# Two-layer graph attention on 8 cores: sums copied and maximum taken at other points, a load on another queue, idle products ahead, and a split last sum

## The diff under test

- `w0b` and `a0s` are loaded on ScalarE's queue; SyncE no longer waits for `zeroed` between the two halves of `x`.
- After TensorE's start-up work, six 128x512 products with the identity go to PSUM bank 2; nobody reads them.
- `sums_out(p)` of ScalarE stands ahead of a pass's last cast instead of behind it; `pair_elu`, `pair_square`, `t_out` and `own_out` move by a cast or so; VectorE's second elu step and its normalization stand up to two tiles later.
- The early maximum's steps on VectorE move from tiles 20, 24, 25 and 31 of the last pass to 18, 22, 23 and 28, TensorE's part with them.
- The last pass's sums are copied ahead of the second half of the first tile's scaled values, and are transposed inside the first tile of layer 1 instead of inside the first two.
- The eight new heads in `accT` are added by VectorE in three halving steps, `x1` is added to that, and TensorE sums only the eight old ones.

```diff
+    AHEAD = 6
         @block.sync
             sp.dma_start(xs[:, 0:NT // 2, :], x[:, 0:NT // 2, :]).then_inc(ld_x[0], 16)
-            sp.wait_ge(zeroed, 1)
-            for t in range(2):
-                sp.dma_start(w0b[t * F:(t + 1) * F, t, 0:F], W0).then_inc(ld_w0, 16)
-            sp.dma_start(a0s[:, :], a0).then_inc(ld_w0, 16)
             sp.dma_start(xs[:, NT // 2:NT, :], x[:, NT // 2:NT, :]).then_inc(ld_x[1], 16)
...
         @block.scalar
+            act.wait_ge(zeroed, 1)
+            for t in range(2):
+                act.dma_start(w0b[t * F:(t + 1) * F, t, 0:F], W0).then_inc(ld_w0, 16)
+            act.dma_start(a0s[:, :], a0).then_inc(ld_w0, 16)
             act.wait_ge(w0T_ps, 1)
...
             for u in range(2 * PN, NU1):
                 p, g, half = (u // 2 - PN) // NG1, (u // 2 - PN) % NG1, u % 2
                 if half == 0:
-                    if p > 0 and g == 0:
-                        sums_out(p - 1)
-                        if p > 1:
-                            pair_hT(p - 2)
...
-                    if p == 2 and g == 5:
+                    if p == 2 and g == 7:
+                        own_out()
+                    if p == 2 and g == 4:
                         t_out(1)
-                    if p > 0 and g == 5:
-                        pair_elu(p - 1)
-                    if p > 0 and g == 6:
-                        pair_square(p - 1)
...
                 else:
...
-                    if p > 1 and g == 3:
+                    if p > 1 and g == 2:
                         t_out(2 * (p - 2))
-                    if p == 3 and g == 4:
+                    if p == 3 and g == 3:
                         t_out(3)
+                    if p > 0 and g == 4:
+                        pair_elu(p - 1)
+                    if p > 0 and g == 5:
+                        pair_square(p - 1)
                     if (p, g) in SQUARES_AT:
                         squares(SQUARES_AT[p, g])
-                    if p == 2 and g == 7:
-                        own_out()
+                    if p < NP - 1 and g == NG1 - 1:
+                        sums_out(p)
+                        if p > 0:
+                            pair_hT(p - 1)
                 cast(u)
 
-            pair_elu(NP - 2)
             pair_square(NP - 2)
...
                 rows(0, 4, H)
+                sums_out(NP - 1)
                 stage(0, 0, range(4, H))
                 mask(0, 2)
-                sums_out(NP - 1)
                 pair_hT(NP - 2)
...
         @block.vector
-            ELU_AT = {19: 0, 22: 1}
-            LN_AT = {22: (0,), 23: (1,), 26: (2,), 27: (3, 4, 5), 28: (6, 7, 8), 29: (9, 10, 11), 30: (12, 13, 14), 31: (15,)}
+            ELU_AT = {19: 0, 24: 1}
+            LN_AT = {24: (0,), 25: (1,), 27: (2,), 28: (3, 4, 5), 29: (6, 7, 8), 30: (9, 10, 11, 12, 13, 14), 31: (15,)}
...
-                    if p == NP - 1 and jt == 20:
+                    if p == NP - 1 and jt == 18:
                         dve.wait_ge(t_sb, EARLY)
...
-                    if p == NP - 1 and jt == 24:
+                    if p == NP - 1 and jt == 22:
                         dve.wait_ge(bmE_tr, 1)
...
-                    if p == NP - 1 and jt == 25:
+                    if p == NP - 1 and jt == 23:
                         link.after_all()
...
-                    if p == NP - 1 and jt == 31:
+                    if p == NP - 1 and jt == 28:
                         dve.wait_ge(bmE_ps, 1)
...
+                dve.wait_ge(new_s, 4)
+                link(nc.vector.tensor_tensor(accT[:, :, 0:4, :], accT[:, :, 0:4, :], accT[:, :, 4:H, :], ALU.add))
+                link(nc.vector.tensor_tensor(accT[:, :, 0:2, :], accT[:, :, 0:2, :], accT[:, :, 2:4, :], ALU.add))
+                link(nc.vector.tensor_tensor(res[:, :, :], accT[:, :, 0, :], accT[:, :, 1, :], ALU.add))
+                link(nc.vector.tensor_tensor(res[:, :, :], res[:, :, :], x1[:, :, :], ALU.add))
                 dve.wait_ge(total_ps, 1)
-                nc.vector.tensor_tensor(res[:, :, :], ps[:, 0, 0:IB * F].rearrange("p (b f) -> p b f", f=F), x1[:, :, :],
+                nc.vector.tensor_tensor(res[:, :, :], ps[:, 0, 0:IB * F].rearrange("p (b f) -> p b f", f=F), res[:, :, :],
                                         ALU.add).then_inc(fstep, 1)
...
         @block.tensor
             nc.tensor.transpose(ps[0:NT, 4, 0:P], wh[:, :, F], identF[:, :]).then_inc(srow_ps, 1)
+
+            for _ in range(AHEAD):
+                nc.tensor.matmul(ps[:, 2, :], identF[:, :], xs[:, 0:CH // F, :].rearrange("p t f -> p (t f)"), start=True,
+                                 stop=True)
...
-                    if p > 1 and jq in (2, 5):
-                        t_scores(2 * (p - 2) + jq // 5)
+                    if p > 1 and jq == 2:
+                        t_scores(2 * (p - 2))
+                    if p == 2 and jq == 5 or p == 3 and jq == 4:
+                        t_scores(2 * (p - 2) + 1)
...
-                    if p == NP - 1 and jq == 7:
+                    if p == NP - 1 and jq == 6:
                         pe.wait_ge(bmE_in, 1)
...
-                    if p == NP - 1 and jq == 10:
+                    if p == NP - 1 and jq == 8:
                         pe.wait_ge(bmE_rep, 1)
...
                         for Q in range(NQ):
                             ready(Q)
                             first(Q)
-                            if g == 0 and jt == 1:
-                                sums_T(NP - 1, 2 + Q)
+                            if g == 0 and jt == 0 and Q == 1:
+                                sums_T(NP - 1, 0)
+                                sums_T(NP - 1, 1)
                         for Q in range(NQ):
                             second(Q).then_inc(pe_quad, 1)
                             if g == 0 and jt == 0:
-                                sums_T(NP - 1, Q)
+                                sums_T(NP - 1, 2 + Q)
...
-                def total(a, h, first=False, last=False):
-
-                    return nc.tensor.matmul(ps[:, 0, 0:IB * F], identF[:, :], a[:, :, h, :], start=first, stop=last)
-
-                for m in range(2):
-                    pe.wait_ge(new_s, m + 1)
-                    for h in (2 * m, 2 * m + 1):
-                        total(accT, h, first=(h == 0))
+                def total(h):
+
+                    return nc.tensor.matmul(ps[:, 0, 0:IB * F], identF[:, :], O[:, :, h, :], start=(h == 0), stop=(h == H - 1))
+
                 pe.wait_ge(old_p, 1)
                 for h in range(OLD_P):
-                    total(O, h)
-                pe.wait_ge(new_s, 3)
-                for h in (4, 5):
-                    total(accT, h)
+                    total(h)
                 for h in range(OLD_P, H):
                     pe.wait_ge(old_s, (h - OLD_P + 1) * IB)
-                    total(O, h)
-                pe.wait_ge(new_s, 4)
-                total(accT, 6)
-                total(accT, 7, last=True).then_inc(total_ps, 1)
+                    last = total(h)
+                last.then_inc(total_ps, 1)
```

## What the kernel has to compute

```python
h = maximum(layernorm(x), 0)
# layer 0: one head, every row, masked by adj
Wh = h @ W
e = leaky_relu((Wh @ a_src)[:, None] + (Wh @ a_dst)[None, :], 0.2)
x = x + elu(softmax(where(adj > 0, e, -9e15), axis=1) @ Wh)

h = maximum(layernorm(x), 0)
# layer 1: 8 heads; the score depends on the edge's class k = clip(adj, 0, 7)
e = S1[i, k, head] + S2[j, k, head]
attn = softmax(where(adj >= 0, leaky_relu(e, 0.2), 0), axis=1)
x = x + concat_heads(attn @ V) @ Pw + Pb
```

## Baseline

| | value |
|---|---|
| median of 3 runs | 632.76 us |
| the profiled execution's own time | 634.54 us |
| its span on the slowest core (core 6) | 632.5 us |
| spans of the 8 cores | 629.6 to 632.5 us |
| granted TensorE clock, mean of each core | 0.978 to 0.989 |
| PE busy | 597.0 us (94%) |
| DVE busy | 564.3 us (89%) |
| ACT busy | 436.6 us (69%) |
| chain that ended last, by engine | PE 58%, DMA 18%, DVE 12%, ACT 5%, issue 5% |
| chain by line, largest | PE L1506 32%, PE L1513 17%, DMA `raw<-in_adj` 15%, DVE L870 5% |

### Profiler output for the unedited kernel

The page is one execution under the profiler, slowest core; times in us unless marked ns, Lnnn a source line. Parts: engine busy times, 40 slices in busy tenths (PEclk is TensorE's granted clock), DMA queues, the critical chain, the costliest instruction groups (busy, mean ns, idle before and its releaser), DMA issues.

```text
span 632.5 us, 9658 instructions; the slowest of 8 cores (629.6 to 632.5 us)
## 1 busy us (share of the span) xinstructions
PE 597.0 (94%) x3574; PEld 203.9 (32%) x3574; DVE 564.3 (89%) x863; ACT 436.6 (69%) x949; POOL 3.0 (0%) x7
## 2 busy tenths in 40 slices
PE   5599979989899997999999999999999999999997
PEld 4335313224233322332332223333332233332236
DVE  6798776899889898799999999999999999999943
ACT  4786989678677655764668966864956888666513
POOL 0000000000000000000000000000000000000001
PEclk9699989999999999799999999999999999999999
DMA  8999999999999944000000200000000000000000
GB/s 236 326 326 287 340 339 338 306 342 343 299 344 339 311 143 133 1 2 2 0 1 33 103 1 1 1 1 1 2 1 1 2 0 2 1 1 2 1 1 13
DMA packets 11766, 77.86 MB, mean 123 GB/s; under 512 B 2137, under 2 KB 2169, under 8 KB 3138
## 3 DMA queue, kind: packets, MB, share of 16 engines
q1 hardware_dynamic: 11714, 77.18, 37.4%
HBM read 76.88 MB, written 0.29 MB: 122 GB/s over the span
## 4 chain that ended last, share of the span: by engine, by line
PE 58%; DMA 18%; DVE 12%; ACT 5%; issue 5%; SPq 1%; DVEq 0%; ACTq 0%
PE ps L1506 32%; PE ps L1513 17%; DMA raw<-in_adj 15%; DVE T L870 5%; PE ps L1313 3%; ACT pos L385 2%; DMA layer_row_scores<-srow 2%; DVE T L1001 2%; PE ps L1550 2%; PE ps L1323 1%; DVE T0s L1001 1%; PE ps L1584 1%; DMA xs<-in_x 1%; ACT R L609 1%; DVE stat L785 1%
## 5 line engine op out<-in xcount | busy, mean ns | idle before, releaser
L1001 DVE SCALAR_TENSOR_TENSOR T<-R,th,M 128x512 f32<-128x512 f32 x336 | 226.8, 742 | 0.3 <-ACT M L623 0.2
L870 DVE SCALAR_TENSOR_TENSOR T<-r,th,pos 128x1024 f32<-128x1024 f32 x128 | 158.2, 1276 | 18.8 <-PE ps L1323 7.1
L633 ACT ACTIVATE Ws<-h,bt 128x64 f32<-128x64 f32 x512 | 130.9, 336 | 56.9 <-PE ps L1513 29.0
L1506 PE MATMUL ps<-T,Ws 128*64 128x512 f32 x672 | 151.3, 596 | 0.1
L385 ACT ACTIVATE pos<-raw 128x2048 bf16<-128x2048 int32 x64 | 121.2, 1908 | 42.4 <-DMA raw<-in_adj 33.2
L1313 PE MATMUL ps<-T,wh 128*64 128x512 f32 x512 | 123.1, 613 | 6.0 <-DVE T L870 5.9
L1001 DVE SCALAR_TENSOR_TENSOR T0s<-R,th,M 128x512 f32<-128x512 f32 x176 | 120.2, 742 | 5.2 <-PE ps L1513 3.3
L1506 PE MATMUL ps<-T0s,Ws 128*64 128x512 f32 x352 | 82.3, 608 | 4.6 <-ACT A0s L512 4.1
L1513 PE MATMUL ps<-T,bt 128*32 128x512 f32 x672 | 80.0, 596 | 1.4 <-DVE T L1001 1.4
L1506 PEld LDWEIGHTS ps<-T,Ws 128*64 128x64 f32 x672 | 46.0, 137 | 99.7 <-issue 92.6
L1323 PE MATMUL ps<-T,d0e 128*32 128x512 f32 x512 | 66.2, 615 | 7.0 <-ACT A0s L512 4.3
(11 more groups left out here) (217 smaller groups left out, 298.1 us busy)
## 6 DMA issues: line engine op xcount, KB each, us to landing
raw<-in_adj SPq DMA_DIRECT2D x64, 1024.0 KB, 19.3
R<-row_scores SPq DMA_DIRECT2D x3, 2048.0 KB, 9.6
r<-layer_row_scores SPq DMA_DIRECT2D x3, 512.0 KB, 22.2
xs<-in_x SPq DMA_DIRECT2D x2, 512.0 KB, 4.8
A0s<-in_qkv SPq DMA_DIRECT2D x1, 390.0 KB
bt<-in_a SPq DMA_DIRECT2D x1, 256.0 KB
row_scores<-sT SPq DMA_DIRECT2D x1, 144.0 KB
bt<-in_Pw SPq DMA_DIRECT2D x1, 128.0 KB
```

The lines of the kernel that those rows point to most:

```text
L633: w = nc.scalar.activation(Ws[:, u, h, :], h0[:, jt, :], ACT.Copy, scale=dd[:, jt, S * H + h:S * H + h + 1])
L870: nc.vector.scalar_tensor_tensor(out=T0[:, num % TS, :], in0=r0[:, p % 2, :], scalar=th0[:, jt:jt + 1], in1=pos[:, (p * NG1 + jt // UJ) % ...
L1001: p = nc.vector.scalar_tensor_tensor(out=T[u][:, h, :], in0=R[g % 2][:, h, :], scalar=th[:, jt, S * H + h:S * H + h + 1], in1=M[:, u, :], ...
L1506: last = nc.tensor.matmul(ps[p0:p0 + F, 3 * Q + hh // 2, :], Ws[:, u, h, :], T[u][:, h, :], start=(jt == j0), stop=(jt == j1 - 1))
```

## Timing with the edit

| | before | after |
|---|---|---|
| median of the timed runs (4 each) | 632.82 us | 622.69 us (621.89 to 623.03) |
| the profiled execution's own time | 634.54 us | 621.89 us |
| its span on the slowest core | 632.5 us | 620.1 us |
| first tile of layer 0 on VectorE (median of 8 cores) | 24.7 us | 28.7 us |
| end of layer 0's last tile on VectorE (median) | 241.8 us | 237.4 us |

What follows compares the result with a forecast made beforehand. TensorE was taken to bound the kernel from about 299 us on, its products there unchanged, so gains lie before or behind: 3.0 + 4.5 + 1.0 + 1.5 = 10.0 us, giving 622.8 us, range 619.3 to 626.5.

Steps and rivals of the forecast that it cites:

- The end: Behind the last projection: TensorE sums O's 16 products while VectorE adds beside it; last add starts 3.0 us sooner.
- The passage into layer 1: Where layer 0 passes into layer 1: VectorE's waits of 1.9 and 3.5 us shrink, up to 5.4 us, counted 4.5.
- The start: Layer 0's start: VectorE's 2.0 us wait for x's second half shrinks, as three small loads leave its way; about 1 us.
- The ends of the passes: Layer 0's pass ends: of TensorE's 4.3 us wait for copied sums, 1.5 us may reach the end.
- the six idle products: Gap before TensorE's first tile: the products fall into it and were counted as nothing.
- The rival that would have made it slower: Three pass ends: ScalarE, waiting for TensorE, holds back casts and adj's ring, some 4 us each, 635 us; slower: chance 0.03.

## Review

### Why the prediction came out right, and where its terms were wrong

The forecast was 622.8 us, made of 3.0 us at the end, 4.5 us where layer 0 passes into layer 1, 1.0 us at the start and 1.5 us at the ends of layer 0's passes; 622.69 us were measured. The first two terms were right in kind and too small; of the last two the times show nothing, and something that the sum did not hold was needed for the second.

**The main cause.** Three parts of the change make the whole gain. The kernel before with only these three, the early maximum's steps at earlier tiles, the eight new heads added by VectorE, and the moved steps of elu and normalization, took 623.49 us against 634.3 us, a ratio of 0.9835 (0.9813 to 0.9857); the whole change on the same chip took 623.71 us, 0.9847 (0.9817 to 0.9878). Of that gain 3.3 us lie at the end and 5.2 to 6.3 us where layer 0 passes into layer 1; the rest, 1.2 to 2.3 us by subtraction, lies in layer 0.

**The end (3.0 us forecast): right.** The sum over heads by TensorE alone took 6.9 us of the chain, the last thing in the kernel but for one add and the store. Split between the engines it runs as 16 products in 3.62 us beside four adds in 1.23, 0.69, 0.42 and 0.42 us. From the first product of the last projection to the store's issue the time fell from 11.24 to 7.95 us, by 3.3 us on every core. (The forecast's own numbers put the end of VectorE's adds at 625.6 us and not at 625.8; the last add hangs on TensorE's sum, so its 3.0 us stand.)

**The passage into layer 1 (4.5 us forecast): the right stretch, more than forecast, and one of its two reasons enough.** From the last tile of layer 0 to the last projection the time fell from between 374.8 and 376.0 us to 369.65 us, by 5.2 to 6.3 us. The forecast added two waits of VectorE, 1.9 us for the exponentials of the rows and 3.5 us for the last pass's transposed sums, as if each needed its own remedy. But both hung on ScalarE, which stood idle 10.05 us for the early maximum and then had the tables, exponentials, scaled values and a mask to make before it copied the sums. And the sum was too small twice: of the 5.4 us of waits 0.9 us were taken off because TensorE must follow, and it followed without a loss; and VectorE's four small steps for the maximum, 0.8 us behind the last tile, were not counted. On the slowest core VectorE began layer 1 2.06 us sooner after its last tile and was spared waits of 0.56 and 3.52 us, 6.1 of the 6.3 us there. With the copies of the last sums put back late the passage stayed at 369.65 us and the time at 623.67 us: the early maximum alone clears ScalarE's list. With the maximum put back late, and the copies early, the passage took 372.4 us and the kernel 627.16 us. The difference to before, 2.4 to 3.6 us, is VectorE's wait for the transposed sums, 2.4 to 3.5 us before and gone there. So the early copies have a worth only where the maximum is late; the two remedies are not to be added.

**What the sum left out: the early maximum needs the moved steps of elu.** The early maximum and the new end alone gave only 4.6 us (630.02 us against 634.58 us), though passage and end were as short as in the changed kernel: layer 0 ended 4.2 us later than before. VectorE takes its steps in order, and the maximum's step then stood behind elu's second step, which waited 2.11 us for ScalarE, and behind a step of the normalization. TensorE waited 5.70 us for the maximum at a product of 8 columns, and came back at the lower of its two clocks (full is 2.4 GHz, the lower level 1.2 GHz): 8 products in 1.94 us instead of 1.06, the 16 behind them in 5.12 us instead of 3.65, a mean granted clock of 0.86 over 25 us. The Trainium skill, "TensorE: Matmul & The Clock Gate", section "Part 1: The HAM clock gate", says that the engine's default is the throttled state and that activity lifts it; the trace agrees, with 5.12 against 3.65 us for the same 16 products. With the elu steps two tiles later, and ScalarE's part of them a cast sooner, the wait was 1.86 us, the clock 1.00 on that core (0.93 on three of the eight), layer 0 ended at 239.0 instead of 246.0 us, and the time was 623.49 us. With the elu steps alone put back to their old places in the changed kernel it took 7.1 us more (630.76 against 623.71 us on the same chip), and layer 0 ended at 246.7 us. The forecast named them nowhere: it priced the maximum by what it released, not by what had to be ready for it sooner.

**The start (1.0 us forecast): wrong twice.** VectorE did come to the second half of `x` 0.7 us sooner (median of the cores), but the small load of `a0`, issued 0.2 us sooner on ScalarE's queue, landed 10.3 us after its issue instead of 3.8, and the first tile began at 28.7 instead of 24.7 us (medians of the cores). This loss did not matter either: with this load and `W0`'s back on SyncE's queue the first tile began at 24.3 us and the kernel took 623.54 us, a ratio of 0.9841 against 0.9838. The traces show where it is made up. By the time the second pass's rows are made, at 76.89 us before and 76.19 us after, the 4.3 us of the slowest core are gone: before, VectorE waited 6.1 us in the first pass for casts of `adj`'s pieces, and ScalarE 9.4 us for the pieces; after, VectorE does not wait for casts there, and ScalarE waits 3.7 us for pieces, which had been loading while the start was held up.

**The ends of the passes (1.5 us forecast): nothing that can be seen.** TensorE's products waited 4.3 us for copied sums at the first pass's end before and not at all after. With these copies put back such waits came to 5.5 us at three pass ends, and yet the kernel took 624.08 us on a chip where the kernel before took 634.3 us, a ratio of 0.9837 (0.9812 to 0.9862), as with the whole change. So those waits were not on the path, or for less than the 1.6 us of that interval. The forecast of nothing for the six idle products held within the same bounds: without them 623.73 us, 0.9831.

**The rival that would have made it slower**, that ScalarE holds back casts while it waits for TensorE's last products, did not come about: ScalarE waits there in the changed kernel (2.24 and 1.25 us at the first pass's end), and with the copies back behind the cast the time is the same within 1.6 us.

So it was luck that the total came out within 0.1 us, since errors cancelled: 2.5 us were counted for the start and the passes, which gave nothing that the runs can show, and 1.0 to 2.1 us too little for the passage and the end. What is left to layer 0 by subtraction is 0.5 to 1.6 us in the whole change. The moved elu steps are the likely source: VectorE's waits for elu's exponential, 6.7 us in three passes before, are gone, and in all eight traces of kernels with these steps moved layer 0 ended at 237.4 to 240.0 us (medians of the cores) as against 241.8 us before, with the early maximum (239.0 us with the new end besides and nothing else of the change) or without it (237.9 us). But no run has these steps alone, and the ratio of the one with the maximum late (0.984 to 0.9923) is too wide to price them. Why the small load took so long on ScalarE's queue was not tried either.

### What to carry to other kernels

Where one engine's list of work hangs on a single small value, move that value ahead, and all the waits behind the list can go at once; do not add the waits as if each were a gain of its own. Before moving it, look at what stands ahead of it in its engine's order, and move that out of the way: an early step behind a wait stops the engine that needs it, and with TensorE the clock falls as well. A wait in a stage paced by transfers, or a later start that gives the transfers a lead, may be worth nothing: one part taken back at a time shows which.

### What the runs showed of the hardware that was not expected

- A load of 0.5 KB issued on ScalarE's queue at 2.26 us, while SyncE's queue held `x`'s second half and the first pieces of `adj`, took 10.3 us to land on the slowest core; on SyncE's queue, ahead of those, it took 3.8 us. Two loads of 16 KB took 6.6 instead of 3.1 us (medians). The Trainium skill, "DMA: Bandwidth & Descriptors", section "Queues, rings and completion order", says that a DMA engine takes turns between the queues that have work for it, a packet at a time; a queue of its own did not spare the small load the wait here.
- A single wait of TensorE for a product of 8 columns, 5.70 us long, with the slow products behind it, let layer 0 end at 246.0 us, 4.2 us later than before the change and 7.0 us later than with the elu steps moved, though it was one event in 250 us.
